# Scatters of routed rows moved on GpSimd's queue, in an attention and mixture-of-experts kernel

## The chip, the cores and the metric

The kernel runs on one core of a Trainium2 chip. The metric is the device time of one execution in microseconds. Before the change three runs took 902.74, 909.17 and 914.73 us; their median is 909.17.

## The reference, cut to what matters

Two blocks follow each other over 16 batches of 100 tokens of width 256, with 361 context rows each:

```
x = x + tanh(g_xattn[0]) * attention0(layernorm(x), ctx, mask)     # 16 heads of 16
x = x + tanh(g_ffn[0])   * experts0(layernorm(x))                  # shared expert + top 2 of 8
x = x + tanh(g_xattn[1]) * attention1(layernorm(x), ctx)
x = x + tanh(g_ffn[1])   * experts1(layernorm(x))                  # top 1 of 8 low-rank experts
```

In `experts0` each token's sigmoid scores choose two of eight experts. Every chosen expert computes `(silu(x @ Wg) * (x @ Wu)) @ Wd` for its tokens; a shared expert of the same form computes it for all, and the weighted results are added.

## The kernel before

The program writes each engine's instruction stream by hand; each engine runs its own in order, and semaphores set the order between them. Attention 0 is a sequence of 16 steps, one per batch b. In a step PE takes the scores of batch b + 1 (`score`, L2034, whose row maxima DVE takes), the transposed scores of batch b with its mask bias (`score_T`, L2053 and L2057, whose exponentials ACT takes, L965), and four weighted sums (`weigh`, L2067), one for each group of four heads. The first sum lies in the middle of the step; the other three, 72 matmul instructions, come behind the last transposed scores. Right behind them comes the value projection of batch b + 2 (`project_v`, L1895), and then the first scores and the turn of the result (`turn_o`, L2077) of the next step. Each finished sum adds one to the semaphore `pv`, each finished tile of transposed scores one to `sT`. ACT's copy of the sums (`copy_o`, L951) waits for `pv`.

Beside this, finished batches go two by two (pair j holds batches 2j and 2j + 1) through the first part of `experts0`: POOL computes the reciprocal deviations (`norm_pair`, L679 and L681), DVE normalizes (L1273), PE turns the rows (L1919) and computes the router's logits, and DVE finds for each token the rows in a DRAM buffer `scr_x`, sorted by expert, to which it goes (`posi`, L1380). POOL then scatters the rows of a batch with two indirect DMAs (`scatter`, L828), one for each of the two chosen experts. There are 32 of them.

POOL's stream in attention 0 has, for each n from 2 to 15: the mask bias of batch n (L690), for n of 8 and more both scatters of batch n - 8, the third piece of the keys of batch n + 1 (`k3`, L702), the transposed bias (L697), and for even n from 4 the deviations of a pair. The scatters at n wait for `sT` of step n - 2, so they start in that step's last three weighted sums. Behind the loop come the deviations of pair 6 and the scatters of batches 8 to 13. Then come the deviations of the last pair (j = 7), two low pieces of expert weights (`low_piece`, L819), and the scatters of batches 14 and 15.

SP's queue issues the loads and stores. At the end of a step it stores the three key pieces (`k_store`, L395), each behind its piece's semaphore, and then loads a context (`ctx_load`, L372).

After attention 0 PE runs 11 shared tiles (L2322, L2337, L2351), whose rows are the normalized ones in SBUF; the last pair is normalized, routed and placed between them. SP loads rows for expert tiles (L630) when all 32 scatters have landed and the table of tiles is there. Then PE runs the expert tiles, 32 at most, of 128 rows each, and the remaining shared tiles, and attention 1 begins. It gathers the experts' results with 32 indirect DMAs on POOL (`gather`, L729).

Of the kernel before, what the change touches and what calls it, by code (L numbers as in the profile page):

```python
# [15 lines left out]
B, S, S2, D, H = 16, 100, 361, 256, 16  # L16
# [10 lines left out]
NHG = H // HQ  # L27
# [42 lines left out]
def build(nc, io, out):  # L70
    ctx = ExitStack()
    with ctx:
        def sb(name, shape, dt=F32):
            return ctx.enter_context(nc.sbuf_tensor(name, shape, dt))

        def sem(name):
            return ctx.enter_context(nc.semaphore(name))

        def dram(name, shape, dt):
            return nc.dram_tensor(name, shape, dt, kind="Internal").ap()  # L80
# [20 lines left out]
        xn = sb("xn", [S, GB, D])  # L101
# [7 lines left out]
        scr_x = dram("scr_x", [E * REGION, D], F32)  # L109
# [17 lines left out]
        Q0, F0, Q1, F1N = range(4)  # L127
# [7 lines left out]
        sn = {n: sem(f"norm_{n}") for n in ("stat", "mv", "veps", "rstd", "xn", "xnT", "xT")}  # L135
# [4 lines left out]
        sa = [{n: sem(f"a{l}_{n}") for n in AN if l == 0 or n not in ("bias", "biasT")} for l in range(2)]  # L140
# [10 lines left out]
        s_scat = sem("rows_scattered")  # L151
# [28 lines left out]
        def asb(name, shape, dt=F32):  # L180
            return ctx.enter_context(nc.sbuf_tensor(name, shape, dt))
# [86 lines left out]
        posi = asb("posi", [S, 2, B], U32)  # L268
# [36 lines left out]
        def normalized(b):  # L305
            return xn4[:, b, :] if b < B - GB else xn[:, b - (B - GB), :]
# [20 lines left out]
        NCONST = 16 * 13  # L327
        NSETUP = 7
        NSTEPPED = NPAIR - 1

        def routed(j):
            return 13 * j + 2 * min(j, NSTEPPED)

        def route_base(j):
            return routed(j) + (2 if j < NSTEPPED else 0)

# [15 lines left out]
        START = 1  # L352
# [307 lines left out]
        def _(pool):  # L660
# [14 lines left out]
            def norm_pair(p, j):  # L675

                t = slice(2 * j, 2 * j + 2)
                pool.wait_ge(sn["mv"], START + B * p + 2 * j + 2)
                nc.gpsimd.tensor_scalar(var_eps[:, t], mean_var[:, t, 1], EPS, None, ALU.add).then_inc(sn["veps"], 1)  # L679
                pool.wait_ge(sn["veps"], START + NORMS[p] + j + 1)  # L680
                nc.gpsimd.tensor_tensor(rstd[:, t], var_eps[:, t], neg_half[:, t], ALU.pow).then_inc(sn["rstd"], 1)  # L681
# [17 lines left out]
            def k3(l, n):  # L699
                a = sa[l]  # L700
                pool.wait_ge(a["k2"], START + n + 1)
                nc.gpsimd.tensor_tensor(kp[:, 2, :, :], kr[:, :, :], kp[:, 1, :, :], ALU.subtract).then_inc(a["k3"], 1)  # L702
# [29 lines left out]
            def attn(l):  # L732
# [63 lines left out]
                if l == 0:  # L796
                    for g in range(NG):
                        add_bias(l, g)
                    for n in range(2, B):
                        bias(n, n % 2, n // 2, False)  # L800
                        if n >= 8:
                            pool.wait_ge(sa[0]["sT"], START + 3 * NHG * (n - 1))
                            scatter(n - 8)
                        if n + 1 < B:
                            k3(l, n + 1)
                        biasT_(n, n % 2, False)
                        if n % 2 == 0 and n >= 4:
                            norm_pair(F0, n // 2 - 2)
                    norm_pair(F0, NPAIR - 2)
                    for b in range(B - 8, B - 2):  # L810
                        scatter(b)
                if l == 1:
                    for g in range(GE):
                        norm(F1N, g)
# [3 lines left out]
                hi, raw, lo = piece(j)  # L818
                nc.gpsimd.tensor_tensor(lo, raw, hi.bitcast(F32), ALU.subtract).then_inc(s0["plo"], 1)  # L819

            def scatter(b):
                j = b // 2
                pool.wait_ge(s0["rt"], START + routed(j + 1))
                pool.wait_ge(sn["xn"], START + B * F0 + 2 * j + 2)
                if j == NPAIR - 1:
                    pool.wait_ge(s_zero, 16 * (1 + E))
                for c in range(2):
                    nc.gpsimd.indirect_dma_start(scr_x, bass.IndirectOffsetOnAxis(posi[:, c, b:b + 1], 0),  # L828
                                                 normalized(b), None).then_inc(s_scat, 16)

            attn(0)
            norm_pair(F0, NPAIR - 1)
            pool.wait_ge(sn["xn"], START + B * F0 + B)
            for j in POOL_PIECES:
                low_piece(j)
            for b in range(B - 2, B):
                scatter(b)
            attn(1)
            pool.wait_ge(sa[1]["x"], START + B)
            norm(F1N, GE)  # L840
# [3 lines left out]
        def _(act):  # L844
# [18 lines left out]
            def score_pair(j):  # L863

                act.wait_ge(s0["lg"], START + j + 1)
                logits = ps[0:S, LOGIT_BANK[j], 0:2 * E]
                if j < NSTEPPED:
                    nc.scalar.activation(sc[:, 2 * j:2 * j + 2, :], logits, ACT.Exp, scale=-1.0).then_inc(s0["sc"], 1)
# [359 lines left out]
        def _(dve):  # L1228
# [82 lines left out]
            def route_part(j, k):  # L1311
# [4 lines left out]
                if k == 0:  # L1316
                    dve.wait_ge(s0["sc"], START + j + 1)
                    if j < NSTEPPED:
                        nc.vector.tensor_scalar(sc[:, bs, :], sc[:, bs, :], 1.0, None, ALU.add).then_inc(r, 1)
                elif k == 1:  # L1320
                    if j < NSTEPPED:
                        dve.wait_ge(r, START + base - 1)
# [1195 lines left out]
```

## Time and profile before

| what | value |
|---|---|
| profiled execution | 914.76 us, span 912.7 us |
| granted clock of PE over the span | 0.952 |
| PE | 797.2 us busy, 87%, 7992 matmuls |
| DVE | 582.5 us, 64% |
| ACT | 470.8 us, 52% |
| POOL | 219.5 us, 24% |
| L828, scatters | 32, 34.4 us, 1074 ns each |
| L729, gathers | 32, 33.9 us, 1061 ns each |

The span is the time from the first instruction to the last of the profiled execution. A busy share is a mean over stages with different limits. In rows of the trace, "idle before" is time in which the engine ran nothing ahead of the instruction, and the arrow names what ended it; "issue" means that nothing in the profile explains it.

### The profile page before, as it was taken

The page shows a single profiled execution, that of the slowest core. Times are in us where ns is not written, and L with a number is a line of the kernel's source. Part 1 is how long each engine was busy: PE and PEld are TensorE (multiplying, and loading weights), DVE is VectorE, ACT ScalarE, POOL GpSimd, SP SyncE. Part 2 cuts the span into 40 slices and gives each one's busy share as a digit, 9 for nine tenths or more (in the row PEclk, how much of TensorE's full clock was granted, in tenths as well). Part 3 has the DMA queues.
Part 4 walks back from the last instruction along what each step waited for, and adds up shares of the span by engine and source line. Part 5 has one row for each costly group of instructions (what it writes and reads, how often), then busy time and mean ns, then how long its engine had stood idle before and what let it go on. Part 6 is the DMA issues. An engine that isn't in the chain of part 4 may idle for free.

```text
span 912.7 us, 22259 instructions
## 1 busy us (share of the span) xinstructions
PE 797.2 (87%) x7992; PEld 615.5 (67%) x7992; DVE 582.5 (64%) x1773; ACT 470.8 (52%) x1004; POOL 219.5 (24%) x213
## 2 busy tenths in 40 slices
PE   5579999998999987899998689888898999878996
PEld 3346677766676665578995367666677677557996
DVE  4867778776676764575545478777787777563332
ACT  2435566555555534645663156556565666544543
POOL 2536122233332213310006244224212112000000
PEclk9889999999999997999999679999999999879999
DMA  6967878777777831633323958888987985000001
GB/s 186 228 153 163 161 150 174 159 151 148 160 156 147 183 63 38 198 95 102 122 88 99 183 129 169 199 182 173 191 174 153 177 164 120 2 1 1 18 19 36
DMA packets 152379, 118.99 MB, mean 130 GB/s; under 512 B 81021, under 2 KB 143849, under 8 KB 152265
## 3 DMA queue, kind: packets, MB, share of 16 engines
q1 hardware_dynamic: 146656, 109.91, 55.3%
q0 software_dynamic: 4096, 6.57, 2.8%
q8 instruction: 64, 1.05, 0.5%
q10 hardware_dynamic: 1520, 1.12, 0.5%
q14 instruction: 43, 0.34, 0.1%
HBM read 77.84 MB, written 39.46 MB: 129 GB/s over the span
## 4 chain that ended last, share of the span: by engine, by line
PE 59%; DMA 13%; DVE 9%; issue 7%; SPq 6%; ACT 3%; POOL 2%; another core or an unknown queue 1%; DVEq 0%; ACTq 0%; POOLq 0%
PE ps L1895 19%; PE ps L2008 7%; DMA cT<-in_ctxT 6%; PE ps L2034 6%; PE ps L2067 6%; PE ps L2057 5%; PE ps L2053 3%; DMA scr_q<-qp 3%; PE ps L2091 2%; DMA QS<-mp 2%; SPq L428 2%; DVE ps L1519 2%; DVE mx L1523 1%; PE ps L2322 1%; SPq L409 1%
## 5 line engine op out<-in xcount | busy, mean ns | idle before, releaser
L965 ACT ACTIVATE prob<-ps 128x400 f32<-128x400 f32 (+1 forms) x384 | 182.5, 500 | 99.6 <-PE ps L2057 90.5
L2034 PE MATMUL ps<-KS,QS 96*100 96x361 bf16 x512 | 166.5, 340 | 25.9 <-DMA QS<-scr_q 10.4
L1519 DVE CUSTOM_DVE_ANT_0 ps<-ps,biasq 100x361 f32<-100x361 f32 x256 | 135.8, 542 | 72.3 <-PE ps L2034 68.5
L1523 DVE TENSOR_REDUCE mx<-ps 100x1 f32<-100x361 f32 x256 | 126.9, 527 | 59.4 <-PE ps L2034 56.8
L2057 PEld LDWEIGHTS ps<-QS,KS 98*128 98x128 bf16 x1536 | 109.8, 101 | 51.2 <-issue 11.2
L2057 PE MATMUL ps<-QS,KS 98*128 98x100 bf16 x1536 | 134.7, 211 | 5.8 <-ACT prob L965 4.2
L2008 PE MATMUL ps<-cT,wk 128*128 128x361 f32 x256 | 102.4, 511 | 21.7 <-DMA cT<-in_ctxT 11.7
L2034 PEld LDWEIGHTS ps<-KS,QS 96*100 96x100 bf16 x512 | 64.2, 127 | 64.4 <-DVE mx L1519 16.6
L2067 PE MATMUL ps<-prob,V 128*17 128x100 f32 (+1 forms) x3072 | 88.6, 255 | 12.7 <-issue 12.7
L702 POOL TENSOR_TENSOR kp<-kr,kp 128x722 bf16<-128x722 f32 x32 | 48.5, 1515 | 191.4 <-ACT kp L936 191.2
L2067 PEld LDWEIGHTS ps<-prob,V 128*17 128x17 f32 (+1 forms) x3072 | 68.1, 99 | 29.8 <-issue 26.5
L2008 PEld LDWEIGHTS ps<-cT,wk 128*128 128x128 f32 x256 | 48.2, 205 | 40.3 <-DMA cT<-in_ctxT 15.0
L931 ACT ACTIVATE kp<-ps,bk 128x361 bf16<-128x361 f32 x64 | 35.3, 553 | 71.6 <-PE ps L2008 53.1
L2053 PE MATMUL ps<-biasT,ident_bf 128*128 128x400 bf16 (+1 forms) x192 | 66.1, 344 | 1.0 <-issue 0.6
L1895 PE MATMUL ps<-wvh,cTh 128*128 128x256 f32 x192 | 61.3, 319 | 0.6 <-DVE kr L1504 0.6
L828 POOL DMA_INDIRECT scr_x<-xn,posi x32 | 34.4, 1074 | 106.7 <-PE ps L2057 73.9
L729 POOL DMA_INDIRECT yg<-scr_y,yposi x32 | 33.9, 1061 | 95.4 <-DMA scr_y<-yt 87.2
L1895 PE MATMUL ps<-wvl,cTh 128*128 128x256 f32 x192 | 55.3, 288 | 0.0
L1895 PE MATMUL ps<-wvh,cTl 128*128 128x256 f32 x192 | 55.1, 287 | 0.0
L1766 DVE TENSOR_TENSOR hlo<-hh,hhi 128x400 fp32r<-128x400 f32 x32 | 18.3, 575 | 54.4 <-ACT hhi L1207 54.2
L1504 DVE SCALAR_TENSOR_TENSOR kr<-ps,bk,kp 128x361 f32<-128x361 f32 x64 | 37.6, 590 | 16.8 <-ACT kp L931 15.8
L1776 DVE TENSOR_TENSOR hx<-ps,sg 128x192 f32<-128x192 f32 (+1 forms) x48 | 17.1, 356 | 43.0 <-ACT sg L1130 41.9
(226 smaller groups left out, 1627.9 us busy)
## 6 DMA issues: line engine op xcount, KB each, us to landing
scr_k<-kp SPq DMA_DIRECT2D x96, 180.5 KB, 5.5
KS<-scr_k SPq DMA_DIRECT2D x64, 270.8 KB
cT<-in_ctxT SPq DMA_DIRECT2D x32, 361.0 KB, 5.0
KS<-scr_k SPq DMA_DIRECT2D x64, 180.5 KB
QS<-scr_q SPq DMA_DIRECT2D x64, 150.0 KB
KS<-scr_k SPq DMA_DIRECT2D x64, 90.2 KB
scr_q<-qp SPq DMA_DIRECT2D x24, 200.0 KB, 3.9
scr_q<-qp SPq DMA_DIRECT2D x48, 100.0 KB, 5.3
```

Source lines behind the costliest of these rows:

```text
L702: nc.gpsimd.tensor_tensor(kp[:, 2, :, :], kr[:, :, :], kp[:, 1, :, :], ALU.subtract).then_inc(a["k3"], 1)
L931: nc.scalar.activation(kp[:, 0, m, :], ps[:, 4 + m, 0:S2], ACT.Identity, bias=bk[l][:, m:m + 1]).then_inc(a["k1"], 1)
L965: nc.scalar.activation(prob[0:KROWS[t], t, hg, :], ps[0:KROWS[t], c % 2, 0:HQ * S], ACT.Exp).then_inc(a["exp"], 1)
L1504: nc.vector.scalar_tensor_tensor(kr[:, m, :], ps[:, 4 + m, 0:S2], bk[l][:, m:m + 1], kp[:, 0, m, :], ALU.add, ALU.subtract).then_inc(a["k_ ...
L1519: nc.vector.tensor_tensor_reduce(ps[0:S, banks[h % len(banks)], 0:S2], ps[0:S, banks[h % len(banks)], 0:S2], biasq[p][:, :], 1.0, -3.0e38, ...
L1523: nc.vector.reduce_max(mx[:, h:h + 1], ps[0:S, banks[h % len(banks)], 0:S2], axis=AX.X).then_inc(a["max"], 1)
L1895: x = mm(dst, w_parts[wp], x_parts[xp], start=first and j == 0, stop=last and j == 2)
L2008: x = mm(ps[:, 4 + m, 0:S2], w_attn[l]["k"][:, k, m * P:(m + 1) * P], cT[p][:, k, 0:S2], start=k == 0, stop=k == KT - 1)
L2034: mm(ps[0:S, banks[h % len(banks)], 0:S2], QS[p][0:SROWS, h, :], KS[p][0:SROWS, h * S2:(h + 1) * S2], start=True, stop=True).then_inc(a["s ...
L2053: mm(dst, ident_bf[0:rows, :], bc(biasT[p][0:rows, t, :].unsqueeze(1), [rows, HQ, S]), start=True, stop=False)
L2057: x = mm(ps[:, c % 2, j * S:(j + 1) * S], KS[p][:, h * S2 + t * P:h * S2 + (t + 1) * P], QS[p][:, h, :], start=l == 1, stop=l == 1 or j == ...
L2067: x = mm(ps[32 * j:32 * j + HD + 1, 6, hg * S:(hg + 1) * S], V1[p][0:KROWS[t], t, HQ * hg + j, :], prob[0:KROWS[t], t, hg, j * S:(j + 1) * ...
```

## The change

The function `scatter` now issues one indirect DMA, for batch `b` and choice `c`; its waits stay. The 32 scatters are numbered i = 2b + c. In the loop the wait on `sT` becomes one on `pv`: all four weighted sums of step n - 2 are done. A table says which scatters go at n: one each at n = 8 to 11, two each at n = 12 to 15, twelve in all. Behind the loop and the deviations of pair 6 POOL waits for the last weighted sum of step 15. Then follow scatters 12 to 19, the deviations of pair 7, the two low pieces without the wait for the last normalized rows, and scatters 20 to 31.

```diff
+        SCATTERS = {8: (0,), 9: (1,), 10: (2,), 11: (3,), 12: (4, 5), 13: (6, 7), 14: (8, 9), 15: (10, 11)}
...
                         if n >= 8:
-                            pool.wait_ge(sa[0]["sT"], START + 3 * NHG * (n - 1))
-                            scatter(n - 8)
+                            pool.wait_ge(sa[0]["pv"], START + NHG * n)
+                            for i in SCATTERS[n]:
+                                scatter(i // 2, i % 2)
...
                     norm_pair(F0, NPAIR - 2)
-                    for b in range(B - 8, B - 2):
-                        scatter(b)
+                    pool.wait_ge(sa[0]["pv"], START + NHG * (B + 1))
...
-            def scatter(b):
+            def scatter(b, c):
                 j = b // 2
                 pool.wait_ge(s0["rt"], START + routed(j + 1))
                 pool.wait_ge(sn["xn"], START + B * F0 + 2 * j + 2)
                 if j == NPAIR - 1:
                     pool.wait_ge(s_zero, 16 * (1 + E))
-                for c in range(2):
-                    nc.gpsimd.indirect_dma_start(scr_x, bass.IndirectOffsetOnAxis(posi[:, c, b:b + 1], 0),
-                                                 normalized(b), None).then_inc(s_scat, 16)
+                nc.gpsimd.indirect_dma_start(scr_x, bass.IndirectOffsetOnAxis(posi[:, c, b:b + 1], 0),
+                                             normalized(b), None).then_inc(s_scat, 16)
 
             attn(0)
+            for i in range(12, 20):
+                scatter(i // 2, i % 2)
             norm_pair(F0, NPAIR - 1)
-            pool.wait_ge(sn["xn"], START + B * F0 + B)
             for j in POOL_PIECES:
                 low_piece(j)
-            for b in range(B - 2, B):
-                scatter(b)
+            for i in range(20, 2 * B):
+                scatter(i // 2, i % 2)
```

## Rows read from the trace of the kernel before

**Rows 1.** Waits of PE, 182 to 345 us: total us, times, longest.
```profile
PE ps L2067 <- issue: 10.7, 24, 0.6
```

**Rows 2.** Timeline of PE: start us, length us, operation, idle before.
```profile
160.71 0.71 PE L2067 MATMUL ps<-prob,V 128*17 128x100 f32 x24
...
167.43 1.75 PE L2067 MATMUL ps<-prob,V 128*17 128x100 f32 x72
...
177.88 0.71 PE L2067 MATMUL ps<-prob,V 128*17 128x100 f32 x24
...
197.54 0.71 PE L2067 MATMUL ps<-prob,V 128*17 128x100 f32 x24
...
216.91 0.71 PE L2067 MATMUL ps<-prob,V 128*17 128x100 f32 x24
...
301.70 1.39 PE L2067 MATMUL ps<-prob,V 128*17 128x100 f32 x51
303.55 0.37 PE L2067 MATMUL ps<-prob,V 128*17 128x100 f32 x5 [0.46 <-issue]
...
305.04 0.59 PE L2067 MATMUL ps<-prob,V 128*17 128x100 f32 x15 [0.49 <-issue]
```

**Rows 3.** Timeline of POOL in step 12, same columns.
```profile
302.09 1.19 POOL L828 DMA_INDIRECT scr_x<-xn,posi  x1 [8.53 <-PE ps L2057]
303.58 0.99 POOL L828 DMA_INDIRECT scr_x<-xn,posi  x1 [0.30 <-issue]
304.61 1.47 POOL L702 TENSOR_TENSOR kp<-kr,kp 128x722 bf16<-128x722 f32 x1
```

**Rows 4.** Timelines of POOL and PE at the first gathers of attention 1.
```profile
531.10 1.11 POOL L729 DMA_INDIRECT yg<-scr_y,yposi  x1 [0.22 <-issue]
...
535.22 1.20 PE L2067 MATMUL ps<-prob,V 128*17 128x100 f32 x24 [1.02 <-issue]
```

**Rows 5.** Instructions of POOL by line, 536 to 700 us: busy us, mean ns.
```profile
L729 POOL DMA_INDIRECT yg<-scr_y,yposi x17 | 17.5, 1032 | 4.3 <-issue 4.3
```

**Rows 6.** Waits of PE, 536 to 700 us.
```profile
PE ps L2057 <- issue: 0.2, 1, 0.2
```

**Rows 7.** Windows: stretch, length, busy us of PE, PEld, DVE, ACT, POOL, clock, DMA.
```profile
347.20:357.40 10.20, 9.09 (x60) 6.89 (x64) 2.71 (x12) 6.45 (x12) 0.00 (x0) 0.50 0.04 12
...
374.50:377.90 3.40, 3.40 (x11) 1.88 (x10) 0.25 (x1) 1.41 (x3) 3.23 (x2) 0.50 0.95 315
377.90:399.00 21.10, 21.10 (x103) 13.89 (x102) 15.88 (x54) 11.42 (x25) 4.55 (x5) 1.00 0.60 177
```

**Rows 8.** The chain that ended last, in order of time: start us, length us.
```profile
305.63 1.62 PE ps L1895 x12
```

**Rows 9.** Timelines of PE, DVE and SP's queue in steps 4 and 5.
```profile
149.97 1.75 PE L2067 MATMUL ps<-prob,V 128*17 128x100 f32 x72
...
158.12 0.41 DVE L1273 TENSOR_SCALAR xn<-x_sb,mean_var,rstd 100x256 f32<-100x256 f32 x1
...
172.42 1.44 SPq L395 DMA_DIRECT2D scr_k<-kp  x3
```

**Rows 10.** Timelines of PE, POOL and ACT at the end of step 14.
```profile
340.47 3.21 PE L2067 MATMUL ps<-prob,V 128*17 128x100 f32 x72
...
341.83 1.19 POOL L828 DMA_INDIRECT scr_x<-xn,posi  x1 [0.22 <-issue]
...
347.75 0.50 ACT L951 ACTIVATE oT_sb<-ps 128x400 f32<-128x400 f32 x1 [6.52 <-remote]
```

**Rows 11.** Timelines of PE, POOL and DVE after step 15.
```profile
364.07 1.23 PE L2067 MATMUL ps<-prob,V 128*17 128x100 f32 x44 [0.99 <-issue]
...
372.98 0.73 POOL L681 TENSOR_TENSOR rstd<-var_eps,neg_half 100x2 f32<-100x2 f32 x1
374.56 3.73 POOL L819 TENSOR_TENSOR Wgul<-Wgu,Wguh 128x768 fp32r<-128x768 f32 x2 [0.85 <-DVE xn L1273]
...
388.40 0.17 DVE L1380 CAST posi<-sj 100x4 uint32<-100x4 f32 x1
```

## The prediction

> **What bounds the kernel now.** The table of the profile has PE busy 87% of the span and POOL, where the change is made, 24%: POOL has time to spare, and what it does to PE counts. So the waits of PE come first. From 182 to 345 us, the steps with scatters, it loses 10.7 us to "issue" in 24 gaps, all in the weighing matmuls of L2067 [rows 1]. The timeline of PE then shows the same work at two speeds. The last three weighted sums of a step are 72 matmuls. In step 5 they start at 167.43 and take 1.75 us. In step 12 they start at 301.70, come in pieces with gaps marked "issue", and end at 305.63, after 3.93 us [rows 2]. POOL's timeline shows what lies beside: two scatters from 302.09 to 304.57, and PE runs freely again from 305.04, 0.47 us later [rows 3]. The starts of the first weighted sums say what that is worth: 160.71 to 177.88 is 17.17 us for a step without scatters, 197.54 to 216.91 is 19.37 us for the same kind of step (odd to even) with two [rows 2]. PE bounds these steps, and each scatter holds it for about 1.1 us.
>
> It holds only a PE that issues densely. In the second attention four gathers, the same kind of instruction, start at 531.10, one per 1.3 us; PE goes on with scores until 534.20, then stands 1.02 us and resumes in the last of them [rows 4]. From 536 to 700 us seventeen more lie beside scores and projections [rows 5], and PE has 0.2 us marked "issue" in all [rows 6]. The last four scatters lie beside the shared tiles between 377.9 and 399.0 us, where PE is busy 21.10 of 21.10 us [rows 7]. I read it as a rate that POOL's descriptor work leaves to PE, with a small stock of instructions ahead of it.
>
> **The change, term by term.** The sum is made against the profiled execution: 914.76 us, its span 912.7. The median of the runs shown is 909.17.
>
> (a) Steps 6 to 13. The wait moves from the last transposed scores to the end of the weighing, and the scatters go from two a step to one (four steps) and then two (four steps). The weighing falls from 3.93 to 1.75 us, 2.2 us a step, as the two periods differ: 8 x 2.2 = -17.6 us.
>
> (b) What they cost in the new place. The 12 matmuls of the value projection take 1.62 us [rows 8], 24 matmuls and loads, where the weighing issues 144 in 1.75. One scatter (1.19) lies wholly beside them; the second reaches 1.2 us into the next step's scores, as the gathers do. Below: nothing. Above: each second one of four steps holds PE for its old 1.1 us, 4.4 us. The stock may also be low right behind the weighing, which no row shows. I take +1.2 us, near the free rows.
>
> (c) What is queued behind them on POOL: the third key part (L702, 1.47), the transposed mask bias, and in the even steps the reciprocal deviations (L679, L681). L702 starts 2.9 us after the weighing does (304.61); behind one scatter it starts after 1.75 + 0.3 + 1.2 = 3.3 us, behind two after 4.6, and ends after 6.0. SP issues the third key store some 6.0 us after the weighing starts even without scatters (two thirds through 172.42 and 1.44, from 167.43), so it waits 0.1 us at most, and so does the context load behind it [rows 2, 3, 9]. The deviations end 8.0 us after the weighing's start, and DVE wants them at 8.15 (158.12 less 149.97) [rows 9]. All this costs nothing, with little to spare. If that cover is gone, a step with two scatters loses what it is late by, 0.5 us or so, within the 4.4 above.
>
> (d) Step 14. Four scatters (b = 8, 9) start at 341.83, in the weighing that starts at 340.47. Its last matmul is recorded up to 343.68, but ACT gets to its copy at 347.75 only, after 6.52 us [rows 10]; what reaches ACT counts. Without scatters and at the half clock granted there the 72 take some 2.9 us, and the copy would start at 343.7. So -4.0 us; -3.0 if ACT had another cause in part, -5.1 at the full clock.
>
> (e) Step 15. Behind that stand PE has 1.2 GHz for 10.2 us (347.20 to 357.40, busy 9.09, ACT 6.45) [rows 7]. Without the stand it should keep 2.4 GHz for most of it; PE's part falls to 4.5 us and ACT's becomes the limit: -3.2. Then the four scatters of b = 10, 11 hold PE in the last weighing (a gap of 0.99 us ahead of its last 44 matmuls, which end at 365.30) and in the scores before it, by about as much and a little more [rows 11]: -2.3. Together -5.5, between -1.5 (no clock gained) and -6.5.
>
> (f) The last pair's normalization. POOL now has eight scatters ahead of it, released by the end of the weighing, E (365.3 on the old scale): 0.3 + 8 x 1.3 = 10.7 us, then 1.0 us for L679 and L681: E + 11.7. Before, the deviations were done at 373.71, E + 8.4 [rows 11]. DVE's normalization, PE's turn of it and the shared tiles behind come 3.3 us later. What POOL has after that does not: low pieces (3.73), eight scatters (10.4) and the gaps make 15 us from the deviations; the last pair's positions come 14.9 us after them (388.57), so the last four scatters, and the expert tiles that need them, keep their distance within 0.5 us [rows 11]. The dropped wait lets a low piece run beside DVE's two normalizations: 0 to 0.5 us, and I take nothing, as POOL's L702 lies beside DVE work in every step. +3.3 us.
>
> (g) PE's stand there grows from 0.8 to 4.1 us and may bring the half clock as the stand of (d) did: 10.2 us in place of the 3.4 from 374.50 [rows 7]. Half of 6.8 is 3.4 at the most, 0 at the least; I take +2.2.
>
> Sum: -17.6 + 1.2 - 4.0 - 5.5 + 3.3 + 2.2 = -20.4 us. The profiled time goes to 894.4, the median to 889.
>
> **Rivals.** *Stalls remain in part.* PE's stock is nearly empty behind the weighing, so the first scatter of eight steps holds it 0.5 us and the second of four 1.1 us: 8.4 us in place of 1.2. For it: only 5 matmuls came through in the first gap between two scatters [rows 2]. Against: the value projection needs a sixth of the weighing's rate. Saves 13.2 us, median 896.
>
> *The stall is not the scatters'.* The longer weighing would belong to the steps' routing work. Then (a) to (e) give nothing and (f) and (g) cost 5.5: median 914.7. Against it: the stalls begin and end with POOL's instructions [rows 2 to 4].
>
> The Trainium skill has a rule that leads to this rival: "PE and ACT never wait on anyone" (SBUF — State Buffer, section "Who interferes with whom"); only DVE and GpSimd lock each other out. By it the scatters cost PE nothing wherever they stand. The trace disagrees, with 3.93 us against 1.75 for the same 72 matmuls.
>
> *Each scatter keeps its stall wherever it lies (slower).* Its place is the shared tiles: eight more scatters there hold PE 1.3 us each, 10.4 us. In the steps only the four scatters that leave are gained, 4.4; (d) and (e) give 9.5; (f) and (g) cost 5.5, and up to 5 more if the clock stays low through more of the tiles. Net +2 to +7, median 911 to 916. It decides from 1.1 us for a scatter beside a shared tile; PE's full 21.10 us beside four of them speak against [rows 7].
>
> **How the numbers follow.** The forecast has 0.67: savings of 16 to 25 us, median 884 to 893. Stalls in part: 0.22, 891 to 900. The two others: 0.03 and 0.04. The last 0.04 is for what I do not see, on either side. The three runs of before differ by 12 us, so a median is good to some 4 us. With 2 in 10 left out the range is 880 to 901. Faster by over 2% needs 18.2 us, about what a measurement of this kernel can tell from no change: four fifths of the forecast's case, 0.54, and a tenth of the second, 0.02, make 0.56. Slower by over 2% is more than the slower rivals give: 0.02. Within: 0.42.
>
> **What would show it.** Right: in steps 6 to 13 the 72 matmuls in 1.75 us and periods near 17.3; scatters that start 0.3 us behind them; ACT's copy of step 14 without its 6.5 us; L681 of the last pair 11.7 us after the last weighing; a longer half clock in the first shared tiles. Wrong: "issue" gaps ahead of L1895, L2034 or L2053 beside scatters (b); waits on context loads (c); gaps between shared tiles at the full clock beside the eight scatters; a table of rows that waits longer for scatters than before.

## The result, and the profile after

The changed kernel takes 897.45 us (median of 10 runs, 894.26 to 905.63) against 907.73 for the kernel before (10 runs on the same chip, 902.74 to 914.73). The ratio is 0.9897, 95% interval 0.986 to 0.9933: faster by about 10 us, within the 2% that the forecast called no change. The forecast was 889 us in a range of 880 to 901, a saving of 20 us: the range held the time, the saving is half of what was forecast. The profiled execution takes 900.42 us, with a span of 898.4.

The page of the changed kernel, first the busy times by engine, then groups by line (busy time, mean ns of one, idle time ahead). Its lines are numbered one higher than before, so L2067 is now L2068; the scatter is still L828. Kernels of the experiments shift by a few lines more.

```profile
PE 789.6 (88%) x7992; PEld 610.8 (68%) x7992; DVE 588.3 (65%) x1773; ACT 469.7 (52%) x1004; POOL 218.5 (24%) x213
...
L2068 PE MATMUL ps<-prob,V 128*17 128x100 f32 (+1 forms) x3072 | 81.2, 254 | 1.6 <-ACT xT L876 1.6
...
L828 POOL DMA_INDIRECT scr_x<-xn,posi x32 | 33.4, 1043 | 103.8 <-PE ps L2068 92.2
```

The weighing no longer waits. What PE waits for in the steps, 182 to 345 us, answers to [rows 1]:

```profile
PE ps L2035 <- DVE mx L1520: 4.7, 7, 1.7
PE ps L2044 <- DVE mxs L1534: 2.0, 2, 1.0
PE ps L1920 <- DVE xn L1274: 1.5, 5, 0.3
PE ps L2054 <- ACT prob L966: 1.3, 4, 0.5
```

The 10.7 us of "issue" in 24 gaps are gone. In their place PE waits 4.7 us for DVE's row maxima (1.0 before), up to 1.7 us at a time. Step 11 shows how. POOL's timeline there, with DVE's and PE's behind it:

```profile
255.92 1.04 POOL L828 DMA_INDIRECT scr_x<-xn,posi  x1 [9.49 <-PE ps L2068]
257.28 0.99 POOL L828 DMA_INDIRECT scr_x<-xn,posi  x1 [0.31 <-issue]
258.30 1.47 POOL L703 TENSOR_TENSOR kp<-kr,kp 128x722 bf16<-128x722 f32 x1
```

```profile
257.55 0.54 DVE L1520 CUSTOM_DVE_ANT_0 ps<-ps,biasq 100x361 f32<-100x361 f32 x1 [1.27 <-PE ps L2035]
...
258.01 2.03 DVE L1320 TENSOR_SCALAR sc<-sc 100x16 f32<-100x16 f32 x1
259.72 0.76 DVE L1520 CUSTOM_DVE_ANT_0 ps<-ps,biasq 100x361 f32<-100x361 f32 x1
```

```profile
258.57 0.34 PE L2058 MATMUL ps<-QS,KS 98*128 98x100 bf16 x4
260.59 0.36 PE L2035 MATMUL ps<-KS,QS 96*100 96x361 bf16 x1 [1.68 <-DVE mx L1520]
```

The first scatter lies beside the value projection (255.51 to 257.21), the second beside the first scores and the turn of the result, and neither costs PE anything there. But they push L703, the third key part, beside a small operation of DVE, L1320 (100x16, the first of the router's). It takes 2.03 us, 0.17 in the kernel before, and its end is L703's end within 0.3 us. DVE's next row maximum is late, and so is PE. Behind this wait PE has the half clock (1.2 GHz) for 3.4 us.

The whole ledger, all kernels of this study in one table. Its times (us) come from the traces: the rise of `pv` for the first weighted sum of a step and for the last of step 15 (E), the end of the last pair's deviations (N, L682), and the start of the first expert tile's first matmul (X, L1896). Its first weight load comes up to 2.6 us ahead of that matmul where PE waits for rows, so the load doesn't mark the start. Each row is one trace.

| kernel | first sum of step 5 to that of 14 | to E | E to N | N to X | sum |
|---|---|---|---|---|---|
| before | 173.3 | 30.6 | 8.4 | 27.7 | 240.0 |
| changed | 162.6 | 20.0 | 12.3 | 34.0 | 229.0 |
| steps alone | 165.3 | 28.3 | 8.4 | 26.2 | 228.2 |
| tail alone | 176.7 | 21.5 | 7.6 | 32.0 | 237.7 |
| key part first | 161.4 | 20.0 | 12.3 | 33.6 | 227.4 |
| wait back | 162.0 | 20.0 | 12.3 | 31.9 | 226.3 |
| one and two | 157.0 | 21.6 | 7.5 | 31.7 | 217.9 |
| block of ten | 156.7 | 20.2 | 7.7 | 34.4 | 219.0 |
| plain operations | 161.6 | 20.0 | 12.3 | 33.6 | 227.6 |
| lone extra | 157.9 | 21.5 | 7.5 | 32.1 | 218.9 |
| one in the weighing | 163.4 | 20.1 | 7.5 | 32.6 | 223.6 |
| block of ten, paced | 156.9 | 21.6 | 7.5 | 43.3 | 229.3 |
| changed, second run | 161.8 | 20.0 | 12.3 | 33.4 | 227.6 |
| lone extra, second run | 159.1 | 20.1 | 7.5 | 34.3 | 221.0 |

Between before and changed the sum falls by 11.0 us. The other 3.3 us between the two spans lie ahead of step 5 and behind the first expert tile, where the change does nothing.

Of N to X, 6.3 us longer, the start is this. DVE's timeline of the changed kernel, POOL's beside it, and the clock of the stretch behind (columns of the last: stretch, its length, PE, PEld, DVE, ACT and POOL busy, PE's granted clock, share of the DMA engines, GB/s):

```profile
355.50 2.21 DVE L1274 TENSOR_SCALAR xn<-x_sb,mean_var,rstd 100x256 f32<-100x256 f32 x2 [3.01 <-POOL rstd L682]
```

```profile
354.74 0.73 POOL L682 TENSOR_TENSOR rstd<-var_eps,neg_half 100x2 f32<-100x2 f32 x1
355.44 1.79 POOL L820 TENSOR_TENSOR Wgul<-Wgu,Wguh 128x768 fp32r<-128x768 f32 x1
359.79 1.80 POOL L820 TENSOR_TENSOR Wgul<-Wgu,Wguh 128x768 fp32r<-128x768 f32 x1 [2.55 <-ACT Wguh L1113]
```

```profile
356.50:363.30 6.80, 5.76 (x18) 3.76 (x18) 2.06 (x5) 3.18 (x5) 3.75 (x4) 0.50 0.88 268
```

The low piece starts with DVE's two normalizations, because its wait is gone, and they take 2.21 us together. PE stands 4.61 us in all and has the half clock for 6.8 us behind it; before it was 3.4 [rows 7]. And beside the eight scatters from 361.79 ACT and PE stand late in the row:

```profile
370.57 0.33 ACT L1131 ACTIVATE sg<-ps 100x192 f32<-100x192 f32 x1 [3.69 <-issue]
```

```profile
371.34 0.38 PE L2338 MATMUL ps<-ident,hx 100*96 100x100 f32 x2 [0.89 <-issue]
372.48 1.08 PE L2352 MATMUL ps<-Wd,hTs 96*100 96x256 f32 x4 [0.76 <-issue]
```

### The profile page after: what moved, and what is told of

Same layout as the page of the kernel before. It is cut to its first block, busy times and chain, and to the rows that moved or that the text cites. A ratio compares the mean times of both kernels' runs of the same rounds, so it can differ in the third digit from the quotient of the medians.

```text
span 898.4 us, 22274 instructions
## 1 busy us (share of the span) xinstructions
PE 789.6 (88%) x7992; PEld 610.8 (68%) x7992; DVE 588.3 (65%) x1773; ACT 469.7 (52%) x1004; POOL 218.5 (24%) x213
## 4 chain that ended last, share of the span: by engine, by line
PE 58%; DMA 13%; DVE 11%; issue 7%; SPq 6%; ACT 4%; POOL 1%; DVEq 0%; ACTq 0%; POOLq 0%
PE ps L1896 18%; PE ps L2009 7%; PE ps L2035 6%; PE ps L2068 5%; PE ps L2058 5%; DMA cT<-in_ctxT 4%; DMA QS<-mp 3%; PE ps L2054 3%; DMA scr_q<-qp 3%; PE ps L2323 2%; PE ps L2092 2%; DMA QS<-scr_q 2%; DVE mx L1524 2%; DVE ps L1520 2%; PE ps L2352 1%
## 5 line engine op out<-in xcount | busy, mean ns | idle before, releaser
L2035 PE MATMUL ps<-KS,QS 96*100 96x361 bf16 x512 | 168.2, 344 | 28.6 <-DVE mx L1520 12.2
L2058 PEld LDWEIGHTS ps<-QS,KS 98*128 98x128 bf16 x1536 | 109.3, 100 | 53.0 <-issue 11.5
L2035 PEld LDWEIGHTS ps<-KS,QS 96*100 96x100 bf16 x512 | 65.0, 128 | 67.3 <-DVE mx L1520 19.4
L703 POOL TENSOR_TENSOR kp<-kr,kp 128x722 bf16<-128x722 f32 x32 | 48.5, 1515 | 191.4 <-ACT kp L937 191.2
L2068 PE MATMUL ps<-prob,V 128*17 128x100 f32 (+1 forms) x3072 | 81.2, 254 | 1.6 <-ACT xT L876 1.6
L2068 PEld LDWEIGHTS ps<-prob,V 128*17 128x17 f32 (+1 forms) x3072 | 65.7, 99 | 14.1 <-issue 8.6
L1896 PE MATMUL ps<-wvh,cTh 128*128 128x256 f32 x192 | 60.7, 316 | 0.6 <-DVE kr L1505 0.6
L828 POOL DMA_INDIRECT scr_x<-xn,posi x32 | 33.4, 1043 | 103.8 <-PE ps L2068 92.2
L1896 PE MATMUL ps<-wvl,cTh 128*128 128x256 f32 x192 | 54.5, 284 | 0.0
L1896 PE MATMUL ps<-wvh,cTl 128*128 128x256 f32 x192 | 54.4, 283 | 0.0
```

The costliest lines, as they stand in the source:

```text
L1896: x = mm(dst, w_parts[wp], x_parts[xp], start=first and j == 0, stop=last and j == 2)
L2035: mm(ps[0:S, banks[h % len(banks)], 0:S2], QS[p][0:SROWS, h, :], KS[p][0:SROWS, h * S2:(h + 1) * S2], start=True, stop=True).then_inc(a["s ...
L2058: x = mm(ps[:, c % 2, j * S:(j + 1) * S], KS[p][:, h * S2 + t * P:h * S2 + (t + 1) * P], QS[p][:, h, :], start=l == 1, stop=l == 1 or j == ...
L2068: x = mm(ps[32 * j:32 * j + HD + 1, 6, hg * S:(hg + 1) * S], V1[p][0:KROWS[t], t, HQ * hg + j, :], prob[0:KROWS[t], t, hg, j * S:(j + 1) * ...
```

## Experiments

Two theories for the missing 10 us follow. **Key part:** in the steps, scatters beside the value projection are free, and what is lost is DVE's, held by POOL's tensor operation behind them; in the tail, the low piece does the same to the normalization. **Fill:** each scatter still holds PE somewhat wherever it lies. Each ratio is to runs of the kernel before on the same chip, with its 95% interval.

**The steps alone.** The loop waits for `pv` and issues two scatters each time; the tail stays as before.

```diff
+        SCATTERS = {n: (2 * n - 16, 2 * n - 15) for n in range(8, 16)}
...
                     norm_pair(F0, NPAIR - 2)
-                    pool.wait_ge(sa[0]["pv"], START + NHG * (B + 1))
+                    for i in range(16, 28):
+                        scatter(i // 2, i % 2)
...
-            for i in range(12, 20):
-                scatter(i // 2, i % 2)
             norm_pair(F0, NPAIR - 1)
+            pool.wait_ge(sn["xn"], START + B * F0 + B)
...
-            for i in range(20, 2 * B):
+            for i in range(28, 2 * B):
```

> The wait moved from sT to pv in the loop, all 16 scatters of the loop behind it, two in every step from 6 to 13; the tail as before the change. Key-and-row theory (what the changed kernel loses in its steps is DVE's small L1320, held by POOL's third key part L703, which the scatters pushed beside it): the last three weighted sums take 1.75 us in every step (7.73 us from first to last pv); the steps behind an even weighing (heads of steps 7, 9, 11, 13) each lose 1.8 to 3.2 us, L1320 takes about 2.0 us in each of them, the other heads lose at most 0.6. Net -17.6 + 8 to 12 = -6 to -10 us, ratio 0.989 to 0.993. Rival, PE is held by the second scatter of each step as it reaches into the next scores: every one of the eight heads loses about 1.1 us with idle time marked issue, L1320 stays at 0.17 us; ratio 0.990. Rival, nothing lost from a scatter pair as such: ratio 0.981. What tells the first two apart is the pattern over odd and even steps and the duration of L1320.

Measured: ratio 0.9931 (0.9902 to 0.9961). Up to step 13 the steps weigh in 7.5 to 7.8 us from the first to the last `pv`. From the last `pv` of a step to the first of the next it takes 11.7, 11.7, 12.9 and 11.5 us for steps 7, 9, 11 and 13, against 9.7 before: 2.0, 2.0, 3.1 and 1.8 lost. For steps 8, 10 and 12 it takes 9.5, 9.5 and 9.6, also with two scatters: 0.0 to 0.05 lost. The loss follows L1320, not the scatters. The view of that line, duration in ns as min, median and max, first of the kernel before, then of this one:

```profile
L1319 DVE TENSOR_SCALAR sc<-sc x7: 168/171/327, 154.2 to 358.9; 100x16 f32<-100x16 f32 x7
```

```profile
L1320 DVE TENSOR_SCALAR sc<-sc x7: 169/2020/2234, 153.5 to 347.9; 100x16 f32<-100x16 f32 x7
```

**The tail alone.** The loop as before, the tail as changed, with four scatters ahead of the last pair's deviations.

```diff
-        SCATTERS = {8: (0,), 9: (1,), 10: (2,), 11: (3,), 12: (4, 5), 13: (6, 7), 14: (8, 9), 15: (10, 11)}
+        SCATTERS = {n: (2 * n - 16, 2 * n - 15) for n in range(8, 16)}
...
-                            pool.wait_ge(sa[0]["pv"], START + NHG * n)
+                            pool.wait_ge(sa[0]["sT"], START + 3 * NHG * (n - 1))
...
-            for i in range(12, 20):
+            for i in range(16, 20):
```

> The loop as before the change (sixteen scatters, two in every weighing), only the tail changed: wait for the last weighted sum, scatters 16 to 19, deviations of pair 7, low pieces without their wait, scatters 20 to 31. From the ledger of the changed kernel: steps 14 and 15 give -10.5 us as they did there, the deviations of the last pair come at E + 0.3 + 4 x 1.3 + 1.0 = E + 6.5, or when their input is there, up to 2 us earlier than before (+3.9 in the changed kernel with eight scatters), and the shared tiles cost +6.3 as there. Net -4 to -8 us, ratio 0.991 to 0.995. If the gain of steps 14 and 15 depended on the loop's scatters being away as well: ratio 1.00.

Measured: 1.0 (0.9973 to 1.0026), outside the 0.991 to 0.995 expected. The two gains came: 9.1 us to E, 0.8 from E to N. But N to X cost 4.3, and the steps were 3.4 us longer than before, in half clocks of steps 9 and 11 that nothing in the tail explains. In the tiles PE stood 4.0 us beside its row of eight scatters (368.45 to 378.9):

```profile
375.54 1.46 PE L2323 MATMUL ps<-Wgu,xT 128*100 128x384 f32 x4
381.00 0.38 PE L2338 MATMUL ps<-ident,hx 100*96 100x100 f32 x2 [4.00 <-DVE hx L1777]
```

**The key part first.** In the loop the key part, the transposed bias and the deviations go ahead of the scatters.

```diff
-                        if n >= 8:
-                            pool.wait_ge(sa[0]["pv"], START + NHG * n)
-                            for i in SCATTERS[n]:
-                                scatter(i // 2, i % 2)
                         if n + 1 < B:
                             k3(l, n + 1)
                         biasT_(n, n % 2, False)
                         if n % 2 == 0 and n >= 4:
                             norm_pair(F0, n // 2 - 2)
+                        if n >= 8:
+                            pool.wait_ge(sa[0]["pv"], START + NHG * n)
+                            for i in SCATTERS[n]:
+                                scatter(i // 2, i % 2)
```

> The changed kernel with the third key part L703, the transposed bias L698 and the deviations L680, L682 put ahead of the step's scatters. Key-and-row theory: L703 ends at E + 2.4 (E is the end of a step's weighing) and L1320 starts there, so it takes 0.17 to 0.3 us again; the heads of steps 7, 9, 11, 13 fall back to 9.4 to 9.7 us, 6.0 us less in sum, and the half clock of step 11 goes; what steps 12 and 14 lost (0.6 each) may stay. About 892 us, ratio 0.983 to 0.986. Rival, the loss is PE held by the scatters themselves: they now start at E + 3.7 to E + 4.6, wholly beside scores, and each holds PE 0.5 to 1.1 us: heads longer by 6 us or more than in the changed kernel at worst, ratio 0.990 to 0.997, with issue gaps ahead of L2035.

Measured: 0.9873 (0.9825 to 0.9921). L1320 takes 0.17 us in every step, and the steps with one scatter (7 to 10) lose nothing: 9.7, 9.4, 9.75 and 9.4 us from `pv` to `pv`. The steps with two still lose: 1.8 us in step 11, 2.1 in step 13, so that the steps together are only 1.2 us shorter than in the changed kernel, not 6.0. Both theories hold, each for its part. In step 13 the scatters now lie beside scores. POOL's and ACT's timelines:

```profile
299.48 1.09 POOL L828 DMA_INDIRECT scr_x<-xn,posi  x1 [0.22 <-issue]
300.87 1.01 POOL L828 DMA_INDIRECT scr_x<-xn,posi  x1 [0.31 <-issue]
```

```profile
300.31 0.50 ACT L966 ACTIVATE prob<-ps 128x400 f32<-128x400 f32 x1
302.28 0.90 ACT L966 ACTIVATE prob<-ps 128x400 f32<-128x400 f32 x2 [1.47 <-PE ps L2058]
```

The transposed scores come to ACT with an idle time of 1.47 us, two at once, 0.4 us behind the second scatter. A lone scatter in the same place (steps 7 and 9) holds nothing; here the second of a pair makes the row maxima, and with them the normalization and PE's turn of it, 0.9 us late. The rest of the 1.8 and 2.1 us goes with a half clock of 3.4 us behind each (from 266.4 and from 304.0).

**The wait back.** The changed kernel with the wait for the last normalized rows ahead of the low pieces.

```diff
             norm_pair(F0, NPAIR - 1)
+            pool.wait_ge(sn["xn"], START + B * F0 + B)
             for j in POOL_PIECES:
```

> The changed kernel with the wait for the last normalized rows put back ahead of the two low pieces (L820). Theory: POOL's low piece held DVE's normalization L1274 for 1.48 us; with the wait it takes 0.41 us again, PE's turn of the last rows comes 1.5 us earlier and the half clock behind it is up to 1 us cheaper; the low pieces and the scatters behind them come 0.5 to 1.5 us later. Net -1 to -2.5 us, ratio 0.987 to 0.9885. Rival, the low pieces and scatters 20 to 27 are what the tiles wait for: what is won at L1274 is lost behind it, ratio 0.9897 as in the changed kernel.

Measured: 0.988 (0.9844 to 0.9916); the interval also holds the changed kernel's 0.9897. The trace tells more: the two normalizations take 0.74 us in place of 2.21, PE waits 3.2 us for them in place of 4.6, the half clock behind is 3.4 us in place of 6.8, and N to X is 2.1 us shorter, 1.5 to 1.7 against the other three traces with the changed tail.

```profile
354.97 0.74 DVE L1275 TENSOR_SCALAR xn<-x_sb,mean_var,rstd 100x256 f32<-100x256 f32 x2 [3.06 <-issue]
```

**One and two in turn.** Built from these: behind the weighing of an odd step two scatters and then the key part; behind that of an even step, whose next head has L1320, the key part, the bias and the deviations, and then one scatter. Two more wait for step 14, four for E, and four lie ahead of the low pieces.

```diff
+        SCATTERS = {8: (0,), 9: (1, 2), 10: (3,), 11: (4, 5), 12: (6,), 13: (7, 8), 14: (9,), 15: (10, 11)}
...
-                        if n >= 8:
+                        if n >= 8 and n % 2 == 1:
                             pool.wait_ge(sa[0]["pv"], START + NHG * n)
...
                             norm_pair(F0, n // 2 - 2)
+                        if n >= 8 and n % 2 == 0:
+                            pool.wait_ge(sa[0]["pv"], START + NHG * n)
+                            for i in SCATTERS[n]:
+                                scatter(i // 2, i % 2)
                     norm_pair(F0, NPAIR - 2)
+                    pool.wait_ge(sa[0]["pv"], START + NHG * B)
+                    for i in range(12, 14):
+                        scatter(i // 2, i % 2)
...
-            for i in range(12, 20):
+            for i in range(14, 18):
                 scatter(i // 2, i % 2)
             norm_pair(F0, NPAIR - 1)
+            for i in range(18, 22):
+                scatter(i // 2, i % 2)
             for j in POOL_PIECES:
                 low_piece(j)
-            for i in range(20, 2 * B):
+            for i in range(22, 2 * B):
```

> Twelve scatters in the steps, placed by what the runs so far showed: behind an odd step's weighing (7, 9, 11, 13) two scatters ahead of the third key part, where two cost 0.1 us; behind an even one (6, 8, 10, 12), whose next head has L1320, the key part, the transposed bias and the deviations first and one scatter behind them, where one cost nothing and a second held PE. Two more scatters behind the weighing of step 14, four behind the last one (E), the deviations of pair 7, four scatters, the low pieces, ten scatters with the last four behind the last positions. Expected: first weighted sum of step 5 to that of step 14 157 to 158.5 us (162.6 in the changed kernel), step 14 to E 20 to 22.5 (20.0), E to the deviations 7.6 as in the kernel with the tail alone, where four scatters stood there (12.3), from them to the first expert tile 28 to 31 (33.9). Together 213 to 219 us in place of 228.9, ratio 0.972 to 0.979. Rival: each head has its own fill, and scatters cost about 0.5 us wherever they lie: 163 us in the steps, ratio 0.982 to 0.987.

Measured: 0.9779 (0.9737 to 0.9821). The steps from 5 to 14 take 157.0 us, 16.3 less than before: all of what the forecast had for them, with the same twelve scatters. PE's waits from 170 to 325 us (this kernel's lines are numbered up to nine higher, so L2053 is L2044 of the changed one and L2044 its L2035):

```profile
PE ps L2053 <- DVE mxs L1543: 2.0, 2, 1.0
PE ps L1929 <- DVE xn L1283: 1.3, 4, 0.3
PE ps L2044 <- DVE mx L1529: 1.0, 4, 0.3
PE ps L2044 <- DMA QS<-scr_q: 0.9, 1, 0.9
```

The four maxima waits are now 1.0 us together, 0.3 at most. N to X came out at 31.7, a little over the 28 to 31 expected, and the trace shows the same thing as in the steps: the low pieces, started by the POOL order at 352.01, held a DVE operation of 100x16 until they ended at 355.58. PE stood 2.0 us and the half clock came. In the six scatters in a row behind them ACT stood 3.9 us once, PE by its recorded starts not at all.

```profile
352.01 3.57 POOL L827 TENSOR_TENSOR Wgul<-Wgu,Wguh 128x768 fp32r<-128x768 f32 x2
```

```profile
353.25 2.37 DVE L1336 TENSOR_TENSOR bsc<-sc,ebias 100x16 f32<-100x16 f32 x1 [2.28 <-ACT sc L880]
```

**A block of ten.** The same, but the wait and the low pieces directly behind the deviations, and ten scatters in an unbroken row.

```diff
             norm_pair(F0, NPAIR - 1)
-            for i in range(18, 22):
-                scatter(i // 2, i % 2)
+            pool.wait_ge(sn["xn"], START + B * F0 + B)
             for j in POOL_PIECES:
                 low_piece(j)
-            for i in range(22, 2 * B):
+            for i in range(18, 2 * B):
```

> As the kernel with one and two scatters in turn, but behind the deviations of pair 7 first the wait for the last normalized rows and both low pieces, and then all fourteen scatters, ten of them back to back beside shared tiles. If a long unbroken row of scatters is what holds PE there (in the changed kernel it ran freely for the first 8.5 us of eight, then stood): from the deviations to the first expert tile 2 to 4 us longer than in the kernel with four ahead of the low pieces, 31 to 34 us, with idle time marked issue or late tiles behind the seventh scatter. If the row's length does not matter: the same time within 1 us.

Measured: 0.9858 (0.9813 to 0.9904), N to X 34.4 us. The row runs from 347.82 to 360.85. By its recorded starts PE works on for 8.5 us. But ACT gets nothing more from it after 352.76, 5 us into the row: the matmuls recorded as ended at 353.98, beside the fifth scatter, reach it at 359.54. ACT stands 6.78 us, where some 1.8 is usual between two tiles, and PE 4.0.

```profile
354.86 1.46 PE L2331 MATMUL ps<-Wgu,xT 128*100 128x384 f32 x4
360.31 0.38 PE L2346 MATMUL ps<-ident,hx 100*96 100x100 f32 x2 [4.00 <-DVE hx L1785]
```

```profile
351.71 1.05 ACT L1121 ACTIVATE Wdeh<-Wd 96x1024 fp32r<-96x1024 f32 x1
359.54 0.33 ACT L1139 ACTIVATE sg<-ps 100x192 f32<-100x192 f32 x1 [6.78 <-remote]
```

**The block paced.** A plain POOL operation into a spare buffer behind each of the ten.

```diff
-            for i in range(18, 2 * B):
+            for i in range(18, 28):
                 scatter(i // 2, i % 2)
+                pool.wait_ge(s_spare, i - 17)
+                nc.gpsimd.tensor_scalar(spareb[:, :, :], spare8[:, :, :], MASKED, None, ALU.mult).then_inc(s_spare, 1)
+            for i in range(28, 2 * B):
+                scatter(i // 2, i % 2)
```

> As the kernel with the block of ten, but behind each of the ten scatters beside shared tiles one plain POOL operation of 0.98 us, so that they start 2.3 to 2.5 us apart in place of 1.3. If PE, ACT and DVE are held by scatters in an unbroken row, past a stock: the stand of 4.0 us in the block of ten is gone. The row now ends some 24 us behind the low pieces, about 7 us later than before, so the rows for the expert tiles come late and PE waits for them instead; the time from the deviations to the first expert tile grows to 37 to 42 us, ratio 0.988 to 0.995. Rival, the stand belongs to something else that happens some 10 us behind the deviations: it is there again, as long as before.

Measured: 0.9953 (0.9921 to 0.9985), N to X 43.3, just over the 37 to 42 expected. PE's only wait from 347 us to the expert tiles is for the rows, which the last scatters bring:

```profile
PE ps L2329 <- DMA xg<-scr_x: 15.2, 1, 15.2
```

The stand in the middle is gone; one scatter per 2.3 us beside tiles holds nothing, ten at one per 1.3 us do.

**Plain operations in the weighing.** The changed kernel, with two POOL operations of 128x300 added where the scatters used to lie.

```diff
                         if n >= 8:
+                            pool.wait_ge(sa[0]["sT"], START + 3 * NHG * (n - 1))
+                            for k in range(2):
+                                pool.wait_ge(s_spare, 1 + 2 * (n - 8) + k)
+                                nc.gpsimd.tensor_scalar(spareb[:, :, :], spare8[:, :, :], MASKED, None,
+                                                        ALU.mult).then_inc(s_spare, 1)
                             pool.wait_ge(sa[0]["pv"], START + NHG * n)
```

> The changed kernel with two plain POOL operations added where the scatters used to lie: behind the wait for the last transposed scores, two TENSOR_SCALAR of 128x300 (0.98 us each, the form of L698) into a spare buffer, in each of the eight steps. It tells whether POOL's being busy beside the weighing holds PE, or what a scatter does. Scatter's own: the last three weighted sums keep 1.75 us (7.73 from first to last pv), ratio 0.989 to 0.991. Any POOL work: 3.9 us again (9.9), 17 us more, ratio 1.007 to 1.01.

Measured: 0.9891 (0.9846 to 0.9937). POOL's and PE's timelines in step 8:

```profile
218.55 2.37 POOL L811 TENSOR_SCALAR spareb<-spare 128x300 bf16<-128x300 uint8 x2 [6.58 <-PE ps L2068]
```

```profile
218.39 1.75 PE L2078 MATMUL ps<-prob,V 128*17 128x100 f32 x72
```

A busy POOL does not hold PE; a scatter does. The scatters start a little later here, and the key part now meets the router's first operation (L1330 here) in steps 7 and 9 (1.35 and 1.31 us) and its third (L1337) in steps 11 and 13 (1.19 and 1.24 us), each until the key part ends; the heads of steps 7, 9, 11 and 13 lose 1.0 to 1.1 us each.

**One in the weighing.** One scatter starts behind the last transposed scores as before the change, the other behind the key part; the tail has the other sixteen.

```diff
+        SCATTERS = {n: (2 * n - 16, 2 * n - 15) for n in range(8, 16)}
...
                         if n >= 8:
-                            pool.wait_ge(sa[0]["pv"], START + NHG * n)
-                            for i in SCATTERS[n]:
-                                scatter(i // 2, i % 2)
+                            pool.wait_ge(sa[0]["sT"], START + 3 * NHG * (n - 1))
+                            scatter(SCATTERS[n][0] // 2, 0)
...
                             norm_pair(F0, n // 2 - 2)
+                        if n >= 8:
+                            scatter(SCATTERS[n][1] // 2, 1)
...
```

> What one scatter costs in the dense place. In each of the eight steps one scatter starts behind the last transposed scores, in the last three weighted sums, as before the change, and the other behind the key part, the transposed bias and the deviations; two behind step 14, four behind E, two ahead of the low pieces, eight last. By the rate theory the one in the weighing holds PE for its own length: 1.1 us a step (before: 2.2 for two), weighted sums 8.8 us from first to last pv, and the other costs nothing: first sum of step 5 to that of step 14 about 157 + 8 x 1.1 = 166 us; against the kernel with the lone extra 8 us more in all, ratio 0.985 to 0.99. Rival: one alone is taken from the stock and only a second in a row holds PE: sums near 7.8 us, 158 us in the steps, ratio 0.976 to 0.981.

Measured: 0.984 (0.9777 to 0.9904). The weighing takes 8.5 to 8.6 us from first to last `pv` in place of 7.7, so one scatter costs 0.8 us there where two cost 2.2: between the two expectations. PE's waits of L2074, the weighing, from 170 to 325 us:

```profile
PE ps L2074 <- issue: 3.6, 7, 0.6
```

**A lone extra.** The kernel with one and two in turn, with one scatter more in every odd turn of the loop, behind the mask bias, 3.5 to 5 us behind the last one; sixteen in the steps, two ahead of the low pieces, four behind them.

```diff
+        SCATTERS = {8: (0,), 9: (2, 3), 10: (4,), 11: (6, 7), 12: (8,), 13: (10, 11), 14: (12,), 15: (14, 15)}
+        EXTRA = {9: 1, 11: 5, 13: 9, 15: 13}
...
                         if n >= 8 and n % 2 == 1:
+                            if n % 2 == 1:
+                                scatter(EXTRA[n] // 2, EXTRA[n] % 2)
                             pool.wait_ge(sa[0]["pv"], START + NHG * n)
...
```

> As the kernel with one and two in turn, with one lone scatter more in every second step, behind the mask bias of the next batch and ahead of the wait for the weighted sums, some 7 us behind the last scatter; sixteen in the steps, two behind step 14, four behind E, two ahead of the low pieces, eight last. If one scatter alone is taken up without a stall, as behind the key part: the steps take 157 to 159 us as without it, and the tiles 0 to 2 us less, ratio 0.970 to 0.977. If it holds PE by its own 1.1 us because the stock is not full there: 4 x 1.1 = 4.4 us more in the steps, ratio 0.977 to 0.983.

Measured: 0.9784 (0.9734 to 0.9834); steps 157.9 us, 0.9 more than without the four, N to X 32.1, 0.4 more, where 0 to 2 less was expected. One of the four extras met scores at a dense moment and the row maxima came 0.9 us late; the others show no wait of their own. With only four scatters behind the low pieces no shared tile waits by more than 0.7 us; PE waits for rows at the end instead:

```profile
PE ps L2324 <- DMA xg<-scr_x: 2.6, 1, 2.6
PE ps L2350 <- DVE hx L1789: 0.7, 1, 0.7
```

**Both again on one chip.**

> The changed kernel itself, so that it stands on one chip beside the kernel with the lone extra: ratio 0.987 to 0.993.

> The kernel with the lone extra again, beside the changed one on one chip: ratio to the kernel before 0.974 to 0.983, 9 to 12 us below the changed kernel.

Measured: the changed kernel 897.2 us, 0.9893 (0.9843 to 0.9943); the lone extra 890.5 us, 0.9815 (0.9765 to 0.9864). That is 6.7 us below the changed kernel, less than the 9 to 12 expected, and 16 below the one before; the ledger's sums differ by 6.6. It and the kernel with one and two in turn (878.1 on a chip where before took 897.3) are the fastest of the study, and these runs don't tell them apart.

## Why the forecast was half right

By its own steps, predicted against the ledger.

**(a) Right.** The 72 matmuls take 1.75 us again, and the scatters start 0.3 us behind them (255.92 against 255.62). The rival by which the stall is not the scatters' falls with it. The same 72 matmuls took 1.75 us beside plain POOL operations and 3.93 beside scatters [rows 2]. The rule of the Trainium skill that the prediction weighed (SBUF — State Buffer, section "Who interferes with whom", "PE and ACT never wait on anyone") fits the first and not the second.

**(b) Right in the mechanism.** Two scatters right behind the weighing, the first beside the value projection and the second beside the next scores, cost 0.0 to 0.05 us in steps 8, 10 and 12 of the steps-alone kernel; 1.2 us in all had been taken.

**(c) The step that failed.** "All this costs nothing, with little to spare": the list of who waits for POOL's later operations was right, and none was late by its semaphore. What it missed needs no semaphore: a POOL operation that is moved can hold a DVE operation that it now lies beside. L703, pushed from 2.9 us behind the weighing's start to 3.2 and 4.5, met L1320. The heads of steps 7, 9, 11 and 13 lost 0.7, 0.2, 3.1 and 1.8 us by it and the half clock behind it. Steps 12 and 14 lost 0.9 more, in small waits for a query load and for ACT. With that, steps 6 to 13 gave 10.65 us in place of 16.4. The kernel with one and two in turn puts twelve scatters in the same steps without that meeting and gets 16.3.

The Trainium skill states this for DVE and GpSimd (SBUF — State Buffer, section "Who interferes with whom"): the two share a port pair, `tensor_scalar` can be among the operations that want it, and a DVE instruction with two inputs from SBUF contends with GpSimd's reads; the other engine blocks fully. By the full blocking, the trace agrees: 2.03 us for 0.17, to 0.3 us behind L703's end. By "whoever issues first", the recorded starts do not: L1320 is recorded at 258.01, L703 at 258.30, and it was L1320 that waited. The prediction had quoted, from the same section, that only these two lock each other out, and did not apply it to the operations that the change moved.

**(d) and (e) Right:** 10.5 us against 9.5.

**(f) Right:** 3.9 us against 3.3. N came 12.3 us behind E, 11.7 forecast; before it was 8.4 [rows 11]. It was also avoidable: with four scatters ahead of the deviations N comes at E + 7.5, when their input is there.

**(g) and the dropped wait, under-sized:** 6.3 us against 2.2. The longer half clock itself came as forecast, 6.8 us for 3.4. First, the low piece beside the normalization cost 1.5 us where "0 to 0.5 us, and I take nothing" stood; the reason given, that L702 lies beside DVE work in every step, was the same mistake as in (c). The wait back brought N to X down by 1.5 to 2.1. Second, eight scatters in an unbroken row do hold the tiles: ACT stands 3.7 us, PE has 1.7 us of idle marked "issue", and a second half clock of 3.4 us follows. In the other five traces with eight in a row here PE stands 2.4 to 4.0 us. So the last pair's positions were done 21.2 us behind the deviations and not 14.9, and with them the last scatters, which (f) had keeping their distance. [Rows 7] showed four of them free, and the forecast stretched that to eight. The runs with a row of ten and with the same ten paced show that it is the row.

So of the missing 9.4 us 5.8 belong to (c) and 4.1 to (g); (d) and (e), 1.0 better, and (f), 0.6 worse, nearly cancel. The rival "stalls remain in part" had the size (13.2 us saved) but by another mechanism; "each scatter keeps its stall" was wrong in the steps and true in part beside the tiles. It was also too simple to speak of one stock and one rate: one scatter in the weighing costs 0.8 us, two cost 2.2, and beside tiles nothing shows before about the fifth in a row.

Left open: what in a scatter holds PE and ACT. Plain POOL work does not, pacing removes it, and in the unbroken rows ACT stood longer than PE; no view here names the resource. As the ends of PE's matmuls are modelled, the traces don't say either whether PE ran late beside the tiles or only its signals came late. A block of instructions (queue q8, 16 KB) loads near each of these stands; but it also loads beside free tiles (before at 386.25, paced at 356.64), and with the wait back ACT and PE stand up to 366.9, before it loads at 369.63. Also not tried: the price of the tiles' eight scatters by leaving them out, as the expert rows would then hold nothing defined. A stretch of 3.4 us at the half clock costs up to 1.7 us, the profiles hold two to five such or longer stretches between step 5 and the expert tiles, and in the kernel with the tail alone it came in steps that the change does not touch, so differences of that size between two traces are not read as effects.

## What to carry to other kernels

When an instruction is moved on an in-order queue, check two lists for all that shifts behind it: who waits for its semaphore, and what other engines run at the same moment; here a DVE operation on 100x16 beside a POOL TENSOR_TENSOR on 128x722 was held to its end. Put indirect DMAs where PE needs few instructions, one or two at a time, rather than saving them up for a row; an average of four in a quiet place says nothing of eight. And spread what is left so that no ready chain (here the last pair's deviations) queues behind them.

## What was not expected of the hardware

A DVE operation on 100x16 took 2.03 us in place of 0.17, as `tensor_scalar` or `tensor_tensor` (bsc, 2.37 us), each time until POOL's TENSOR_TENSOR ended; the same DVE line beside POOL's TENSOR_SCALAR of uint8 to bf16 took 0.17. A scatter's hold on PE depends on density: 0.8 us for one and 2.2 for two in the weighing, about 0.9 for the second of two beside scores, nothing for two of which the first lies beside the value projection, 4.0 of PE and 6.8 of ACT for ten in a row beside tiles and nothing for the same ten at 2.3 us each.
